# A post-norm transformer layer on 8 cores: the value bias added at the weighted values' copy, and the value tiles copied by two engines

## The chip, the cores and the metric

The kernel is one program for all 8 cores of one Trainium2 chip. Each core has its own TensorE (PE, matrix products), VectorE (DVE), ScalarE (ACT), GpSimd (POOL) and SyncE (SP, which here only starts DMAs). The metric is the device time of the slowest core in microseconds (us). No core waits for another: every core has its batch, its half of the heads and its rows of the output.

## The reference

```python
# x: (4, 1024, 128); 16 heads of 64
q = einsum('bse,hde->bhsd', x, Wq) + bq;  k, v alike with (Wk, bk), (Wv, bv)
scores = where(causal, -inf, q @ k.T / 8)
att = softmax(scores) / 8
z = einsum('bhst,bhtd->bhsd', att, v)       # then z.reshape(b, s, h * dh) @ proj
x = layernorm(x + z @ proj)
x = layernorm(x + ffn(x))                   # 16 routed experts, top 2, and a shared one
```

The rows of `att` sum to 1/8. So adding `bv` to every row of `v` and adding `bv / 8` to every row of `z` give the same `z`.

## The kernel before, in words

A core takes one batch and 8 heads, as four pairs of heads (n = 0 to 3). A pair has 8 tiles of 128 queries; g counts tiles over all pairs (32 in all), and a **turn** is one tile and one head, so there are 64 turns. The order of work is written out by hand: each engine has its own loop over turns, and semaphores tie the loops together. Every engine does its instructions strictly in the order in which its loop issues them.

In a turn PE turns older probabilities (`transposes`, turn - 4), computes new scores (`scores`), multiplies probabilities and values (`weighted_values`, from turn 8 on), and does one of the shared uses of a PSUM bank that `M_AT[turn]` names: values, later query and key projections, and so on. DVE takes row maxima (L932), ACT takes exponentials (L806), DVE reciprocals (L938), POOL scales the probabilities (L354). After the transposes ACT and DVE each copy one half of `ps_t` to `pt` (`copy_probs`, L781 and L783).

The **values** of all 8 heads come first: tile t = 0 to 7 (128 rows of x by 512 columns, three matmuls each, L474) in turns 0, 1, 2, 3, 4, 5, 5, 6. Even tiles use the bank `ps_m`, odd ones `ps_z`. DVE's `take_values` (L928) of a tile stands in DVE's loop at the start of the turn after; it adds the bias `bv`, which the host has spread over 128 rows (128 x 512, 256 KB, loaded on SP's queue, L298), and writes `v`. It counts `m_freed` up. PE waits on `m_freed` before it fills a bank again, tile t waiting for tile t - 2.

The **weighted values** of the first two query tiles (L606, turn 8) need both halves of `pt` and all 8 value tiles: `if n == 0: pe.wait_ge(m_freed, M_OF["v", QT - 1] + 1)`. ACT's `take_z` (L819) then copies `ps_z`, which holds z with the columns of two heads on its 128 partitions, to `zt`, 16 times in all. `sg`, the buffers of the expert stage's silu, reuse the tile `bv` once the values are done.

Of the kernel before, what the change touches and what calls it, by code (L numbers as in the profile page):

```python
# [20 lines left out]
ALU = mybir.AluOpType  # L21
# [4 lines left out]
P = 128  # L26
# [8 lines left out]
QT = S // P  # L35
# [67 lines left out]
M_OF = {use: i for i, use in enumerate(M_USES)}  # L103

# [26 lines left out]
def layer(nc, d, out):  # L131
    with ExitStack() as ctx:
# [21 lines left out]
        bv = sb("bv", [P, HCOLS])  # L154
# [57 lines left out]
        sg = [bv[:, 0:CHUNK], bv[:, CHUNK:2 * CHUNK], raw[:, NT * CHUNK:(NT + 1) * CHUNK]]  # L212
# [10 lines left out]
        bias_in, wv_in, wqk_in, bv_in = sem("bias_in"), sem("wv_in"), sem("wqk_in"), sem("bv_in")  # L223
# [9 lines left out]
        m_filled, m_hi, m_freed = sem("m_filled"), sem("m_hi"), sem("m_freed")  # L233

# [56 lines left out]
        with nc.Block() as block:  # L291
            @block.sync
            def _(sp):
# [4 lines left out]
                sp.dma_start(bv[:, :], d["b_v"]).then_inc(bv_in, 16)  # L298
                sp.dma_start(wqk_raw[:, :, P:HCOLS], d["w_qk"][:, :, P:HCOLS]).then_inc(wqk_in, 16)

                def swap_heads(n, chunk):

                    if n > 1:
                        sp.wait_ge(scores_done, 2 * QT * (n - 1) + 2 * HALF + 1)
                    sp.wait_ge(m_freed, M_OF["qk", n, 2 * chunk + 1] + 1)
# [164 lines left out]
            def _(pe):  # L470
# [51 lines left out]
                def scores_of_pair(g, heads=(0, 1)):  # L522

                    n, qt = divmod(g, QT)
                    w = (qt + 1) * P
                    hi, lo = qk[:, n % 2, 0], qk[:, n % 2, 1]
                    rows = [slice(0, DH), slice(DH, P)]
                    at_least(pe, exp_done, 2 * g - 2 if qt > 0 else 2 * g + heads[-1] - 1)
                    pe.wait_ge(m_freed, M_OF["qk", n, 1] + 1)
                    for i, (x, y) in enumerate(((hi, hi), (hi, lo), (lo, hi))):  # L530
                        for h in heads:
                            nc.tensor.matmul(score_tile(g, h), x[rows[h], 0, qt * P:(qt + 1) * P],  # L532
                                             y[rows[h], 1, 0:w], start=i == 0, stop=False)
                    if g == 0:
                        pe.wait_ge(consts, 1)
                    for version in range(2):
                        for h in heads:
                            hide_future(score_tile(g, h)[:, w - P:w], h, version)

                def scores_of_head(g, h):  # L540
# [8 lines left out]
                    if qt == HALF:  # L549
                        pe.wait_ge(m_freed, M_OF["qk", n, 3] + 1)  # L550
                        pe.wait_ge(swapped, 64 * (n + 1))
# [18 lines left out]
                def transposes(g, h):  # L570
# [5 lines left out]
                    if u == 0:  # L576

                        pe.wait_ge(m_freed, M_OF["qk", 0, 3] + 1)
# [13 lines left out]
                def weighted_values(gm, part):  # L592

                    n, m = divmod(gm, MT)
                    if part == 0:
# [3 lines left out]
                        if n == 0:  # L599
                            pe.wait_ge(m_freed, M_OF["v", QT - 1] + 1)  # L600
# [42 lines left out]
                def shared(use):  # L643

                    if use == ("qk", 1, 0):
                        pe.wait_ge(m_freed, M_OF["v", QT - 1])
                    elif use[0] != "v":
                        pe.wait_ge(m_freed, M_OF[use])
                    elif use[1] >= 2:
                        pe.wait_ge(m_freed, M_OF[use] - 1)  # L650
# [14 lines left out]
                def gate_up(q):  # L665
# [7 lines left out]
                    elif k == 0:  # L673
                        pe.wait_ge(m_freed, M_OF["xT", NPAIR - 1] + 1)
# [7 lines left out]
                def expert_weights(c, k):  # L682

                    if k == 1:
                        pe.wait_ge(m_freed, M_OF["wT", c] + 1)
                        pe.wait_ge(sel_steps, 2)
# [99 lines left out]
            def _(act):  # L786
# [22 lines left out]

                def take_z(gm):  # L810
# [8 lines left out]
                    nc.scalar.copy(dst, src).then_inc(z_done, 1)  # L819
# [21 lines left out]
                def silu(q):  # L841
                    if q < EARLY:
                        act.wait_ge(m_freed, M_OF["gu", q] + 1)
# [8 lines left out]
                act.dma_start(bqk[:, :, :], d["b_qk"]).then_inc(bias_in, 16)  # L852

# [56 lines left out]
            def _(dve):  # L910
# [13 lines left out]
                def take_values(t):  # L924
                    dve.wait_ge(m_filled, M_OF["v", t] + 1)
                    if t == 0:
                        dve.wait_ge(bv_in, 16)
                    nc.vector.tensor_tensor(v[:, t, :], v_bank(t), bv[:, :], ALU.add).then_inc(m_freed, 1)  # L928
# [12 lines left out]
                def first_moments(n):  # L941
# [5 lines left out]
                    at_least_apart(dve, m_freed, M_OF["out", n] + 1, passed_dve)  # L947
# [17 lines left out]
                def gate_logits(c):  # L965
# [4 lines left out]
                    dve.wait_ge(m_freed, M_OF["logits", c] + 1)  # L970
# [98 lines left out]
                for chunk, x_in in enumerate((x_in0, x_in1)):  # L1069
# [124 lines left out]
```

## Time and profile before

| what | us |
|---|---|
| time, median of 3 runs (lowest, highest) | 181.95 (180.9, 182.97) |
| time of the profiled execution | 181.71 |
| span of its slowest core, core 0 | 180.1 |
| spans of the other cores | 178.0 to 180.0 |
| PE busy in core 0's span | 162.0 (90%) |
| DVE, ACT, POOL busy | 121.2, 104.6, 82.6 |

The rows come from core 0 of the profiled execution. Its time is 1.61 us more than its span: that part lies ahead of the first instruction and behind the last one. The ends of PE's instructions are modelled and its matmuls overlap, so the distance from one start to the next says more than a duration.

### The profile page before, as it was taken

What the parts mean: (1) busy time and instruction counts of PE and PEld (TensorE: products, weight loads), DVE (VectorE), ACT (ScalarE), POOL (GpSimd) and SP (SyncE); (2) the same over time, 40 slices, a digit from 0 to 9 for tenths busy, and PEclk for the clock granted to TensorE, in tenths of its full rate; (3) what the DMA queues carried; (4) which work ended last, traced back from release to release, by engine and by line L of the source; (5) the groups of instructions that cost most, each with busy time, mean ns of one, the idle gap of its engine ahead of it and who ended that gap; (6) DMA issues with size and microseconds to landing.
All of it is one profiled execution on the core that took longest, in us unless ns stands there. A gap on an engine that the chain in (4) does not pass through costs nothing.

```text
span 180.1 us, 5382 instructions; the slowest of 8 cores (178.0 to 180.1 us)
## 1 busy us (share of the span) xinstructions
PE 162.0 (90%) x1668; PEld 118.9 (66%) x1668; DVE 121.2 (67%) x316; ACT 104.6 (58%) x250; POOL 82.6 (46%) x126
## 2 busy tenths in 40 slices
PE   5679998999999899999989999999999996898790
PEld 2346576667567766765776666678677785797690
DVE  1488978886747688574778858576884615448853
ACT  3543488785758478665846866585698805026200
POOL 7499334443725345422443578979677000100303
PEclk9999999999999999999999999999999998799998
DMA  5849983203608000370720018040000004000000
GB/s 106 232 95 233 275 303 85 71 0 78 159 13 206 21 4 0 63 177 0 172 69 0 4 36 197 5 118 5 0 4 0 4 14 102 2 0 4 18 15 29
DMA packets 15323, 13.13 MB, mean 73 GB/s; under 512 B 9280, under 2 KB 11200, under 8 KB 15296
## 3 DMA queue, kind: packets, MB, share of 16 engines
q1 hardware_dynamic: 13952, 12.27, 27.4%
q10 hardware_dynamic: 1344, 0.53, 1.1%
q8 instruction: 14, 0.23, 0.5%
q14 instruction: 13, 0.11, 0.2%
HBM read 4.14 MB, written 0.26 MB: 24 GB/s over the span
## 4 chain that ended last, share of the span: by engine, by line
PE 76%; issue 6%; DVE 5%; ACT 4%; DMA 3%; POOL 2%; ACTq 1%; SPq 1%; POOLq 0%; DVEq 0%
PE ps_z L606 20%; PE ps_t L586 12%; PE ps_s L554 10%; PE ps_m L474 9%; PE ps_s L532 6%; PE ps_m L618 5%; PE ps_s L474 4%; PE ps_t L707 3%; DMA raw<-w_v 3%; ACT probs L806 2%; PE ps_s L517 2%; PE ps_z L474 1%; DVE negmax L932 1%; DVE qk L916 1%; POOL split L393 1%
## 5 line engine op out<-in xcount | busy, mean ns | idle before, releaser
L354 POOL TENSOR_SCALAR probs<-probs,rinv 128x128 f32<-128x128 f32 (+7 forms) x64 | 47.6, 747 | 53.4 <-DVE rinv L938 53.4
L932 DVE TENSOR_REDUCE negmax<-ps_s 128x1 f32<-128x128 f32 (+7 forms) x64 | 48.2, 753 | 13.0 <-PE ps_s L517 12.8
L806 ACT ACTIVATE probs<-ps_s,negmax 128x128 f32<-128x128 f32 (+7 forms) x64 | 47.7, 745 | 6.0 <-DVE negmax L932 5.1
L606 PE MATMUL ps_z<-pt,v 128*64 128x256 f32 (+1 forms) x320 | 38.4, 368 | 0.5 <-DVE pt L783 0.4
L781 ACT COPY pt<-ps_t 128x384 f32<-128x384 f32 (+5 forms) x48 | 23.0, 479 | 24.7 <-PE ps_t L586 24.5
L783 DVE COPY pt<-ps_t 128x384 f32<-128x384 f32 (+5 forms) x48 | 26.5, 553 | 13.9 <-PE ps_t L586 13.9
L586 PEld LDWEIGHTS ps_t<-ident,probs 64*128 64x128 f32 x576 | 23.6, 139 | 9.4 <-issue 8.1
L586 PE MATMUL ps_t<-ident,probs 64*128 64x64 f32 x576 | 28.9, 229 | 0.1
L554 PE MATMUL ps_s<-kq 64*128 64x320 f32 (+3 forms) x96 | 26.0, 376 | 1.9 <-ACT probs L806 1.8
L606 PEld LDWEIGHTS ps_z<-pt,v 128*64 128x64 f32 x320 | 20.9, 136 | 10.1 <-issue 1.8
L554 PE MATMUL ps_s<-qk 64*128 64x320 f32 (+3 forms) x96 | 26.2, 379 | 0.4 <-ACT probs L806 0.2
L441 POOL TENSOR_TENSOR veps<-mv,epst 128x1 f32<-128x1 f32 x8 | 1.5, 190 | 34.6 <-DVE mv L950 17.5
L554 PEld LDWEIGHTS ps_s<-kq 64*128 64x128 f32 x96 | 15.1, 186 | 3.0 <-issue 2.7
L554 PEld LDWEIGHTS ps_s<-qk 64*128 64x128 f32 x96 | 15.1, 186 | 2.7 <-issue 2.5
L474 PE MATMUL ps_m<-split 128*128 128x512 f32 x48 | 15.3, 427 | 0.9 <-POOL split L395 0.6
L532 PE MATMUL ps_s<-qk 64*128 64x128 f32 (+3 forms) x96 | 13.5, 346 | 0.8 <-DVE qk L916 0.6
L517 PE MATMUL ps_s<-hide 64*128 64x128 bf16 (+1 forms) x128 | 13.4, 208 | 0.0
L938 DVE RECIPROCAL rinv<-rowsum 128x1 f32<-128x1 f32 x64 | 10.0, 156 | 4.4 <-ACT probs L806 3.7
L474 PE MATMUL ps_s<-xn,split 128*128 128x256 f32 x84 | 12.1, 290 | 0.8 <-DVE probs L1034 0.8
L806 ACT ACTIVATION_READ_ACCUMULATOR probs<-ps_s,negmax 128x1 f32 x64 | 12.8, 200 | 0.0
L532 PEld LDWEIGHTS ps_s<-qk 64*128 64x128 f32 x96 | 8.8, 186 | 5.1 <-issue 4.7
L474 PEld LDWEIGHTS ps_s<-xn,split 128*128 128x128 f32 x84 | 10.6, 188 | 1.7 <-issue 1.5
(133 smaller groups left out, 209.3 us busy)
## 6 DMA issues: line engine op xcount, KB each, us to landing
kq<-qk SPq DMA_DIRECT2D x8, 512.0 KB, 6.2
kq<-qk SPq DMA_DIRECT2D x8, 256.0 KB, 3.6
raw<-w_gate_up SPq DMA_DIRECT2D x2, 512.0 KB, 7.3
zs<-zt SPq DMA_DIRECT2D x8, 128.0 KB, 2.4
zs<-pt SPq DMA_DIRECT2D x6, 128.0 KB, 2.4
pw<-proj SPq DMA_DIRECT2D x1, 512.0 KB, 7.7
wd<-w_down SPq DMA_DIRECT2D x1, 512.0 KB, 6.3
raw<-w_qk SPq DMA_DIRECT2D x1, 384.0 KB, 6.6
```

Source lines behind the costliest of these rows:

```text
L354: nc.gpsimd.tensor_scalar(row, row, rinv[:, h, g % RING:g % RING + 1], SCALE, ALU.mult, ALU.mult).then_inc(probs_done, 1)
L474: last = nc.tensor.matmul(bank, a[x], b[y], start=i == 0, stop=i == 2 and not open_end)
L517: last = nc.tensor.matmul(tile[:, first:P], hide[rows, version, 0, :], hide[rows, version, 1, first:P], start=False, stop=version == 1)
L532: nc.tensor.matmul(score_tile(g, h), x[rows[h], 0, qt * P:(qt + 1) * P], y[rows[h], 1, 0:w], start=i == 0, stop=False)
L554: nc.tensor.matmul(score_tile(g, h)[:, keys[s]], source[s][rows[s], x, 0, qt * P:(qt + 1) * P], source[s][rows[s], y, 1, keys[s]], start=i ...
L586: last = nc.tensor.transpose(ps_t[:, half, at:at + DH], probs[rows, head, g % RING, kt * P:(kt + 1) * P], ident[rows, rows])
L606: last = nc.tensor.matmul(ps_z[h * DH:(h + 1) * DH, i0 * P:2 * P], v[:, kt, cols], pt[:, h, gm % 2, kt, i0:2, :].rearrange("p i q -> p (i ...
L781: nc.scalar.copy(dst, src).then_inc(evac_act, 1)
L783: nc.vector.tensor_copy(dst, src).then_inc(evac_dve, 1)
L806: nc.scalar.activation(probs[:, h, g % RING, 0:w], score_tile(g, h), ACT.Exp, bias=negmax[:, h, g % RING:g % RING + 1], accum_out=rowsum[: ...
L932: nc.vector.tensor_reduce(negmax[:, h, g % RING:g % RING + 1], score_tile(g, h), AX.X, ALU.max, negate=True).then_inc(max_done, 1)
L938: nc.vector.reciprocal(rinv[:, h, g % RING:g % RING + 1], rowsum[:, h, g % RING:g % RING + 1]).then_inc(rinv_done, 1)
```

## The change

The bias is no longer added to v. The host gives it as 128 x 4 (`bv[:, n]` holds the 128 columns of pair n on the partitions). ACT's queue loads it behind `b_qk`, DVE scales it by 1/8 into `bvs`, and `take_z` becomes an activation (Identity) with `bvs[:, n]` as its bias instead of a plain copy. The 256 KB load on SP's queue is gone. Even value tiles are copied by DVE at the place where it added before; odd ones by ACT, in the turn after the tile's matmuls, behind that turn's exponentials. Each engine has a counter of its own (`v_act`, `v_dve`); `m_freed` no longer counts the values, and `FREED_OF` gives its new numbers.

```diff
-                sp.dma_start(bv[:, :], d["b_v"]).then_inc(bv_in, 16)
...
-                            pe.wait_ge(m_freed, M_OF["v", QT - 1] + 1)
+                            pe.wait_ge(v_act, QT // 2)
+                            pe.wait_ge(v_dve, QT // 2)
...
-                        pe.wait_ge(m_freed, M_OF[use] - 1)
+                        pe.wait_ge(v_act if use[1] % 2 else v_dve, use[1] // 2)
...
+                def take_values(t):
+                    act.wait_ge(m_filled, M_OF["v", t] + 1)
+                    nc.scalar.copy(v[:, t, :], v_bank(t)).then_inc(v_act, 1)
...
-                    nc.scalar.copy(dst, src).then_inc(z_done, 1)
+                    if gm == 0:
+                        act.wait_ge(scaled, 2)
+                    nc.scalar.activation(dst, src, ACT.Identity, bias=bvs[:, n:n + 1]).then_inc(z_done, 1)
...
+                act.dma_start(bv[:, :], d["b_v"]).then_inc(bias_in, 16)
...
-                act.wait_ge(bias_in, 16)
+                act.wait_ge(bias_in, 32)
...
                         exponentials(*divmod(turn - 1, 2))
+                    for use in M_AT.get(turn - 1, ()):
+                        if use[0] == "v" and use[1] % 2 == 1:
+                            take_values(use[1])
...
-                    nc.vector.tensor_tensor(v[:, t, :], v_bank(t), bv[:, :], ALU.add).then_inc(m_freed, 1)
+                    nc.vector.tensor_copy(v[:, t, :], v_bank(t)).then_inc(v_dve, 1)
...
-                        dve.wait_ge(bias_in, 16)
+                        dve.wait_ge(bias_in, 32)
                         nc.vector.tensor_scalar(bqs[:, :], bqk[:, 0, :], SCALE, None, ALU.mult).then_inc(scaled, 1)
+                        nc.vector.tensor_scalar(bvs[:, :], bv[:, :], SCALE, None, ALU.mult).then_inc(scaled, 1)
...
-                        if use[0] == "v":
+                        if use[0] == "v" and use[1] % 2 == 0:
                             take_values(use[1])
```

On ACT, turns 5 to 8 before: the rows are copies of transposed probabilities (`pt`), exponentials (`probs`), the first projection of pair 1 (`qk`) and the first copy of z (`zt`).

```order
L781 COPY pt<-ps_t 128x2x64 [waits t_done]
L806 ACTIVATE probs,rowsum<-ps_s,negmax 128x384 [waits max_done] x2
L781 COPY pt<-ps_t 128x2x2x64 [waits t_done]
L806 ACTIVATE probs,rowsum<-ps_s,negmax 128x512 [waits max_done,t_done]
L797 ACTIVATE qk<-ps_m,bqs 128x512 [waits m_filled]
L806 ACTIVATE probs,rowsum<-ps_s,negmax 128x512 [waits max_done,t_done]
L819 COPY zt<-ps_z 128x16x16 [waits pv_done]
```

And now, from turn 2 on, with the turns in which the first two odd tiles stand:

```order
L816 COPY v<-ps_z 128x512 [waits m_filled]
L810 ACTIVATE probs,rowsum<-ps_s,negmax 128x256 [waits max_done] x2
L816 COPY v<-ps_z 128x512 [waits m_filled]
L785 COPY pt<-ps_t 128x2x64 [waits t_done]
L810 ACTIVATE probs,rowsum<-ps_s,negmax 128x384 [waits max_done] x2
L816 COPY v<-ps_z 128x512 [waits m_filled]
L785 COPY pt<-ps_t 128x2x2x64 [waits t_done]
L810 ACTIVATE probs,rowsum<-ps_s,negmax 128x512 [waits max_done,t_done]
L816 COPY v<-ps_z 128x512 [waits m_filled]
L801 ACTIVATE qk<-ps_m,bqs 128x512 [waits m_filled]
L810 ACTIVATE probs,rowsum<-ps_s,negmax 128x512 [waits max_done,t_done]
L829 ACTIVATE zt<-ps_z,bvs 128x16x16 [waits pv_done,scaled]
```

Each odd tile's copy stands behind an exponential, and the last one (tile 7) between the seventh exponential and the projection of pair 1.

On PE, from the last value tile to the first weighted values, before:

```order
L474 MATMUL ps_z<-split 128x512 [waits m_freed]
L474 MATMUL ps_z<-split 128x512 x2
L586 MATMUL ps_t<-ident,probs 128x64 [waits probs_done,evac_act,evac_dve]
L586 MATMUL ps_t<-ident,probs 128x64 x7
L474 MATMUL ps_m<-split 128x512 [waits m_freed,wqk_split]
L474 MATMUL ps_m<-split 128x512 x2
L606 MATMUL ps_z<-pt,v 64x256 [waits probs_done,evac_act,evac_dve,m_freed]
```

And now:

```order
L477 MATMUL ps_z<-split 128x512 [waits v_act]
L477 MATMUL ps_z<-split 128x512 x2
L589 MATMUL ps_t<-ident,probs 128x64 [waits probs_done,evac_act,evac_dve]
L589 MATMUL ps_t<-ident,probs 128x64 x7
L477 MATMUL ps_m<-split 128x512 [waits m_freed,v_dve,wqk_split]
L477 MATMUL ps_m<-split 128x512 x2
L610 MATMUL ps_z<-pt,v 64x256 [waits probs_done,evac_act,evac_dve,v_act,v_dve]
```

PE's own order is the same; two of its waits now ask ACT's counter of value tiles, and the first weighted values ask both counters.

## Rows read from the trace of the kernel before

**Rows 1.** Windows: stretch, us, busy of PE, PEld, DVE, ACT, POOL, clock.

```profile
5.00:11.70 6.70, 4.13 (x24) 2.63 (x22) 4.49 (x9) 4.20 (x8) 3.85 (x6) 1.00 0.54 157
...
11.70:22.70 11.00, 10.73 (x71) 6.87 (x71) 9.40 (x25) 4.46 (x16) 7.78 (x9) 1.00 1.02 246
```

**Rows 2.** Timeline around the first weighted values: start, us, engine, line.

```profile
21.24 0.46 PE L586 MATMUL ps_t<-ident,probs 64*128 64x64 f32 x8
21.41 0.69 DVE L928 TENSOR_TENSOR v<-ps_z,bv 128x512 f32<-128x512 f32 x1
21.63 0.98 PE L474 MATMUL ps_m<-split 128*128 128x512 f32 x3
21.80 0.37 ACT L781 COPY pt<-ps_t 128x256 f32<-128x256 f32 x1 [2.03 <-PE ps_t L586]
22.02 0.41 DVE L783 COPY pt<-ps_t 128x256 f32<-128x256 f32 x1
22.07 0.69 ACT L806 ACTIVATE probs<-ps_s,negmax 128x512 f32<-128x512 f32 x1
22.65 0.20 ACT L806 ACTIVATION_READ_ACCUMULATOR probs<-ps_s,negmax 128x1 f32 x1
22.69 0.87 PE L606 MATMUL ps_z<-pt,v 128*64 128x256 f32 x8
22.74 0.69 ACT L797 ACTIVATE qk<-ps_m,bqs 128x512 fp32r<-128x512 f32 x1
```

**Rows 3.** Waits of PE: who waited for whom, us, times, longest.

```profile
PE ps_z L606 <- DVE pt L783: 0.4, 1, 0.4
```

**Rows 4.** Timeline of ACT and PE at value tiles 3 and 7.

```profile
14.12 0.19 ACT L806 ACTIVATION_READ_ACCUMULATOR probs<-ps_s,negmax 128x1 f32 x1
14.78 0.86 PE L474 MATMUL ps_z<-split 128*128 128x512 f32 x3
15.76 0.79 PE L532 MATMUL ps_s<-qk 64*128 64x384 f32 x6
...
19.58 0.19 ACT L806 ACTIVATION_READ_ACCUMULATOR probs<-ps_s,negmax 128x1 f32 x1
20.34 0.97 PE L474 MATMUL ps_z<-split 128*128 128x512 f32 x3
```

**Rows 5.** Groups by line and shape: count, busy us, mean ns, idle before.

```profile
L783 DVE COPY pt<-ps_t 128x512 f32<-128x512 f32 x12 | 8.2, 687 | 5.2 <-PE ps_t L586 5.2
L806 ACT ACTIVATE probs<-ps_s,negmax 128x256 f32<-128x256 f32 x8 | 3.8, 474 | 1.4 <-DVE negmax L932 1.3
L819 ACT COPY zt<-ps_z 128x256 f32<-128x256 f32 x8 | 3.0, 373 | 4.5 <-PE ps_z L606 4.3
L928 DVE TENSOR_TENSOR v<-ps_z,bv 128x512 f32<-128x512 f32 x4 | 2.7, 677 | 0.1
L838 ACT COPY v<-ps_m 128x512 f32<-128x512 f32 x4 | 2.3, 587 | 1.2 <-PE ps_m L474 1.0
L781 ACT COPY pt<-ps_t 128x256 f32<-128x256 f32 x4 | 1.5, 373 | 2.2 <-PE ps_t L586 2.0
L873 ACT ACT_TABLE_LOAD x1 | 1.3, 1283 | 0.0
```

**Rows 6.** Timeline at the last copy of z.

```profile
146.46 0.37 ACT L819 COPY pt<-ps_z 128x256 f32<-128x256 f32 x1 [2.48 <-PE ps_z L606]
```

**Rows 7.** Timeline of the start: bias, value weights, first values.

```profile
1.50 0.45 ACTq L852 DMA_DIRECT2D bqk<-b_qk  x1
...
7.05 0.16 DVE L1077 TENSOR_SCALAR bqs<-bqk 128x4 f32<-128x4 f32 x1
...
8.47 1.73 POOL L393 TENSOR_SCALAR split<-raw 128x512 fp32r<-128x512 f32 x1 [2.70 <-DMA raw<-w_v]
...
11.76 0.93 PE L474 MATMUL ps_m<-split 128*128 128x512 f32 x3 [0.60 <-POOL split L395]
```

**Rows 8.** DMA issues: queue, count, KB, us to landing.

```profile
bqk<-b_qk ACTq DMA_DIRECT2D x1, 4.0 KB, 3.9
```

More of the change, by code:

```diff
@@ L103 @@
 M_OF = {use: i for i, use in enumerate(M_USES)}
+FREED_OF = {use: sum(u[0] != "v" for u in M_USES[:i]) for i, use in enumerate(M_USES)}
 HIDDEN = [NT - 1] + list(range(NT - 1))
@@ L153, in layer @@
         bqs = sb("bqs", [P, NPAIR])
-        bv = sb("bv", [P, HCOLS])
+        sgs = sb("sgs", [P, 2 * CHUNK])
+        bv = sb("bv", [P, NPAIR])
+        bvs = sb("bvs", [P, NPAIR])
         pw = sb("pw", [P, HP, E])
@@ L210, in layer @@
         hid = [x[:, 0:NT * CHUNK].rearrange("p (j t) -> p j t", j=NT) for x in (raw, spent)]
-        sg = [bv[:, 0:CHUNK], bv[:, CHUNK:2 * CHUNK], raw[:, NT * CHUNK:(NT + 1) * CHUNK]]
+        sg = [sgs[:, 0:CHUNK], sgs[:, CHUNK:2 * CHUNK], raw[:, NT * CHUNK:(NT + 1) * CHUNK]]
         res = x_tok
@@ L233, in layer @@
         m_filled, m_hi, m_freed = sem("m_filled"), sem("m_hi"), sem("m_freed")
+        v_act, v_dve = sem("v_act"), sem("v_dve")
         swapped = sem("swapped")
@@ L304, in swap_heads @@
                         sp.wait_ge(scores_done, 2 * QT * (n - 1) + 2 * HALF + 1)
-                    sp.wait_ge(m_freed, M_OF["qk", n, 2 * chunk + 1] + 1)
+                    sp.wait_ge(m_freed, FREED_OF["qk", n, 2 * chunk + 1] + 1)
                     cols = slice(chunk * BANK, (chunk + 1) * BANK)
@@ L528, in scores_of_pair @@
                     at_least(pe, exp_done, 2 * g - 2 if qt > 0 else 2 * g + heads[-1] - 1)
-                    pe.wait_ge(m_freed, M_OF["qk", n, 1] + 1)
+                    pe.wait_ge(m_freed, FREED_OF["qk", n, 1] + 1)
                     for i, (x, y) in enumerate(((hi, hi), (hi, lo), (lo, hi))):
@@ L549, in scores_of_head @@
                     if qt == HALF:
-                        pe.wait_ge(m_freed, M_OF["qk", n, 3] + 1)
+                        pe.wait_ge(m_freed, FREED_OF["qk", n, 3] + 1)
                         pe.wait_ge(swapped, 64 * (n + 1))
@@ L576, in transposes @@
                     if u == 0:
-                        pe.wait_ge(m_freed, M_OF["qk", 0, 3] + 1)
+                        pe.wait_ge(m_freed, FREED_OF["qk", 0, 3] + 1)
                     at_least(pe, evac_act, u)
@@ L643, in shared @@
                 def shared(use):
[L645 to L648, printed above, removed]
+                    if use[0] != "v":
+                        pe.wait_ge(m_freed, FREED_OF[use])
+                        if use == ("qk", 1, 0):
+                            pe.wait_ge(v_dve, QT // 2)
                     elif use[1] >= 2:
-                        pe.wait_ge(m_freed, M_OF[use] - 1)
+                        pe.wait_ge(v_act if use[1] % 2 else v_dve, use[1] // 2)
                     {"qk": project, "v": values, "out": project_out, "xT": transpose_rows, "logits": logits,
@@ L673, in gate_up @@
                     elif k == 0:
-                        pe.wait_ge(m_freed, M_OF["xT", NPAIR - 1] + 1)
+                        pe.wait_ge(m_freed, FREED_OF["xT", NPAIR - 1] + 1)
                         pe.wait_ge(su_done, NT)
@@ L684, in expert_weights @@
                     if k == 1:
-                        pe.wait_ge(m_freed, M_OF["wT", c] + 1)
+                        pe.wait_ge(m_freed, FREED_OF["wT", c] + 1)
                         pe.wait_ge(sel_steps, 2)
@@ L842, in silu @@
                     if q < EARLY:
-                        act.wait_ge(m_freed, M_OF["gu", q] + 1)
+                        act.wait_ge(m_freed, FREED_OF["gu", q] + 1)
                         gate = v[:, 2 * q, 0:CHUNK]
@@ L946, in first_moments @@
                     nc.vector.tensor_tensor(x1pre[:, n, :], ps_m[:, 0:E], x_tok[:, n, :], ALU.add).then_inc(m_freed, 1)
-                    at_least_apart(dve, m_freed, M_OF["out", n] + 1, passed_dve)
+                    at_least_apart(dve, m_freed, FREED_OF["out", n] + 1, passed_dve)
                     nc.vector.bn_stats(stats[:, 0, n, :], x1pre[:, n, :]).then_inc(stats_done, 1)
@@ L1164 @@
     qk_b = np.stack([a["L0_attn_bq"], a["L0_attn_bk"]]).reshape(2, HALVES, NPAIR, P)
-    v_b = a["L0_attn_bv"].reshape(HALVES, 1, HCOLS)
+    v_b = a["L0_attn_bv"].reshape(HALVES, NPAIR, P)
     def by_tile(w):
@@ L1186 @@
             "b_qk": qk_b[:, half].transpose(2, 0, 1),
-            "b_v": np.broadcast_to(v_b[half], (P, HCOLS)),
+            "b_v": v_b[half].T,
         }
```

6 lines of the change are left out of this document (2 added, 4 removed).

## The prediction

> **What bounds the kernel now.** I read the windows first. From the first value tile to the first weighted values (11.70 to 22.70) PE is busy 10.73 of 11.00 us and DVE 9.40 [rows 1]. PE runs without gaps worth naming, so this stretch is bound by PE's own sequence, and DVE, though nearly full, costs PE little. Then I read the timeline at the end of that stretch, for that is where all eight value tiles must be there [rows 2]. PE's transposes of tile 1 start at 21.24 and end at 21.70; ACT and DVE each copy their half (21.80 and 22.02); PE projects pair 1 meanwhile (21.63); the first weighted values start at 22.69. The waits name who released them: DVE's copy to `pt` [rows 3], which ended at 22.43, 0.26 us before PE started. That copy was late because DVE first took value tile 7 (21.41 to 22.10) [rows 2]. So at this place there are two inputs, pt and v, and both came through DVE, v first.
>
> **The change part by part.**
>
> *The wait at the first weighted values.* This is the main term. PE now also waits there for ACT's copy of tile 7. In ACT's order that copy stands behind the copy of tile 1's transposes and the seventh exponential, and ACT can't start these before the transposes are there. In the trace this run of work is ACT's copy at 21.80, the exponential at 22.07, the read of its sum at 22.65, and the next instruction, the copy of pair 1's projection, at 22.74 [rows 2]. Tile 7 takes that last one's place. Its price: the trace shows no ACT copy of a value tile, but ACT copies the same bank and shape (128 x 512, PSUM to the tile `v`) on line 838 in 587 ns [rows 5]. So the copy runs from 22.74 to 23.33. From the end of a releasing instruction to the start of the released one it took 0.10 us (PE's transposes, 21.70, to ACT, 21.80) to 0.26 us (DVE's copy, 22.43, to PE, 22.69) [rows 2]. PE starts the weighted values at 23.43 to 23.59 instead of 22.69: 0.74 to 0.90 us later. What is queued behind it on PE is everything: the next scores, the next transposes, pair 1's later projections; what is queued behind tile 7 on ACT is pair 1's projection and the eighth exponential, which start about 0.6 us later and so stay ahead of the PE work that is 0.8 us later. PE holds the order, so I see nothing that gives the time back: all later work is started by PE's results, and no load or other clock of its own ends a later wait. I pass it to the end in full.
>
> ScalarE's speed at copies can be weighed here. The rows say 587 ns on ACT against 687 ns on DVE for a copy of 128 x 512 fp32 out of PSUM [rows 5]. [...]
>
> *The earlier odd tiles.* Tile 3 may use `ps_z` again when ACT has copied tile 1, behind the second exponential, whose read of the sum starts at 14.12 [rows 4]. The next instruction can start 0.09 us after such a read starts (22.65 to 22.74) [rows 2], so tile 1 is copied from 14.21 to 14.80 and PE starts tile 3 at 14.90 to 15.06 instead of 14.78. Tile 7's matmuls wait for tile 5, behind the sixth exponential (19.58): 19.67 to 20.26, so PE starts them at 20.36 to 20.52 instead of 20.34 [rows 4]. From tile 3 to the next scores there are 0.98 us (14.78 to 15.76), from tile 7 to the transposes 0.90 (20.34 to 21.24), though both follow three matmuls of one shape [rows 2, 4]; so 0.08 of the first delay is slack. What is left is 0.02 to 0.2 us at either place, one after the other; I take 0.1 for both, 0 to 0.3 as bounds.
>
> *What DVE gets back.* Four additions of 677 ns [rows 5], 2.7 us. But PE's idle time in the whole stretch is 0.27 us [rows 1], so that is all that a freer DVE can give PE ahead of the transposes, and there POOL holds some of it too. Behind the transposes DVE's copy of `pt` will be earlier, and that no longer matters because ACT's copy is the last. I take 0, with -0.27 as the bound. The four even copies cost what the additions did (687 against 677 ns) [rows 5].
>
> *The bias in the copy of z.* No row shows this activation. A pair of rows shows the step: 128 x 256 out of PSUM takes ACT 373 ns as a copy and 474 ns as an activation with a bias column (the exponential, which also sums) [rows 5]. So 0 to 0.10 us for each of 16 copies, and I take 0.10. Fifteen have cover: ACT sat idle 4.5 us ahead of eight of them [rows 5], waiting for PE, and the copies behind them wait for PE again. The last one stands on the path to the output projection, with ACT idle 2.48 us ahead of it [rows 6]: +0.10. If the cover were gone it would be 16 x 0.10 = 1.6.
>
> *The loads.* The 4 KB of `b_qk` were issued on ACT's queue at 1.50 [rows 7] and landed 3.9 us later, at 5.4 [rows 8]. The new load is issued 0.45 behind it and should land about 5.9. DVE waits for both ahead of `bqs` at 7.05 [rows 7], so 1.1 us are in hand; the extra scaling (0.16, as `bqs` took) falls into the time before the next input arrives. If the load came more than 1.1 us later than I think, the queries would be late one for one. I take 0. The 256 KB that go came behind the value weights in the same queue, and the 384 KB of the other projections move up into their place. The value weights could land a little earlier (POOL was idle 2.70 us for them and PE 0.60 us behind that [rows 7]) or, with the 128 small pieces of the new load, a little later. I take 0, with bounds -0.6 and +0.1.
>
> *Sum.* 0.82 (the middle of 0.74 and 0.90) + 0.1 + 0.1 = 1.0 us, on the profiled execution 181.71 + 1.0 = 182.71. The median of the runs is 0.24 us above that execution, so 182.95.
>
> **The rivals.**
>
> *It comes out level.* The value weights land 0.6 us or more earlier, since one load fewer stands in the queue. Then PE's first value tile starts when its scores are out of the way, 0.60 us earlier [rows 7], and with DVE's 0.27 us the sum is 1.0 - 0.87 = +0.13: 182.1. It decides at a landing 0.6 us earlier. For it: PE's wait there ends with POOL's split of these weights, which ended its own wait with that landing. Against it: the removed load is behind the weights, not ahead, and another takes its place at once.
>
> *Slower by a per cent.* The bias column is paid on PE's path at every copy of z, because the next weighted values use the same bank and wait for it: 181.95 + 0.9 + 1.6 = 184.45. It decides at whether these copies end the waits of L606. Against it: of L606 the waits show one in all, 0.4 us, and on DVE [rows 3].
>
> *Table loads.* The last two copies of z come after the silu table is loaded. If Identity is not in that table, each brings a load of 1.283 us [rows 5] and one back; at the last copy ACT's 2.48 us of idle time hide it [rows 6], at the other one does not: about +1.3, 184.25. The Trainium skill (ScalarE: Activation LUTs, The hidden batching unit) says that identity is in every table set, so by it this costs nothing; no row shows it for silu's.
>
> *The clock.* PE now stands still for about 0.9 us. If its clock fell from 2.4 to 1.2 GHz for it, a busy stretch like the 10.73 us here would lose several us. Against it: from 5.00 to 11.70 PE was idle for 2.57 of 6.70 us and the granted clock was 1.00 [rows 1].
>
> **How the numbers follow.** Forecast 0.66, level 0.13, bias on the path 0.09, table loads 0.03, clock 0.03, something unseen 0.06. A measurement of this kernel tells about 1% (1.8 us) from no change. The forecast is +0.55%, so it and the level case count as the same, less their tails; the bias, table and clock cases are slower: faster 0.04, same 0.77, slower 0.19. The range takes the level case with the bound of the runs' scatter, 181.7, up to the bias case, 184.4.
>
> **What would show it.** In the new profile PE's first weighted values should wait for ACT's copy of v (odd tile), about 0.8 us idle, and start near 23.6; that copy should read 0.58 to 0.60 us and start right behind the seventh exponential. PE's tile 3 should start 0.1 to 0.3 later. The copies of z should read 0.45 to 0.48 us, four table loads should remain, and DVE's `bqs` should not move. The prediction is wrong if the value weights land well before 8.4, if the weighted values don't wait for ACT, or if the time behind 24 us shrinks.

## The result and the profile after

The changed kernel took 184.03 us (median of 17 runs, 183.39 to 184.47), the kernel before 182.55 us in runs on the same chip: a ratio of 1.0096, 95% interval 1.0071 to 1.0121. It is slower by about 1%, some 1.75 us by the ratio. Ratios, and means over runs, leave out executions in which the cores of one die ran longer at a lower granted clock, or which were over 1.5% slower than the fastest of their kernel.

The profiled execution of the changed kernel took 184.47 us; its slowest core is core 4, with a span of 182.9 us. The start of a core varies by more than the change moves, so the eight cores were cut at the same events in their timelines and averaged. A "projection" below is line 622 (618 before the change) for the last pair.

| mean of 8 cores, us | first value tile starts | to PE's transposes of tile 1 | to the first weighted values | to the last copy of z | to the last output projection | to the end | span |
|---|---|---|---|---|---|---|---|
| before | 11.96 | 9.42 | 1.45 | 123.75 | 4.83 | 27.70 | 179.1 |
| changed | 12.26 | 9.63 | 2.54 | 123.69 | 5.54 | 28.09 | 181.8 |
| difference | +0.30 | +0.21 | +1.09 | -0.06 | +0.71 | +0.39 | +2.6 |

Two stretches carry most of it, and both are as long on every core to within 0.1 us. First the timeline of the changed kernel around the first weighted values, the place of [rows 2], on core 4:

```profile
23.33 0.46 PE L589 MATMUL ps_t<-ident,probs 64*128 64x64 f32 x8
...
23.72 0.96 PE L477 MATMUL ps_m<-split 128*128 128x512 f32 x3
...
23.89 0.38 ACT L785 COPY pt<-ps_t 128x256 f32<-128x256 f32 x1 [1.56 <-PE ps_t L589]
23.90 0.42 DVE L787 COPY pt<-ps_t 128x256 f32<-128x256 f32 x1 [0.54 <-PE ps_t L589]
...
24.37 0.69 ACT L810 ACTIVATE probs<-ps_s,negmax 128x512 f32<-128x512 f32 x1
...
24.96 0.19 ACT L810 ACTIVATION_READ_ACCUMULATOR probs<-ps_s,negmax 128x1 f32 x1
25.05 0.58 ACT L816 COPY v<-ps_z 128x512 f32<-128x512 f32 x1
...
25.52 0.70 ACT L801 ACTIVATE qk<-ps_m,bqs 128x512 fp32r<-128x512 f32 x1
...
25.88 0.87 PE L610 MATMUL ps_z<-pt,v 128*64 128x256 f32 x8 [1.19 <-ACT v L816]
```

DVE's half of `pt` is there at 24.32. The weighted values start at 25.88, 0.25 us after ACT has copied tile 7. PE's waits name the same releaser:

```profile
PE ps_z L610 <- ACT v L816: 1.2, 1, 1.2
```

The row of [rows 3] is no match for it. The kernel before has its one long wait of L606 120 us further on, on core 0:

```profile
142.91 0.65 PE L606 MATMUL ps_z<-pt,v 128*64 128x256 f32 x4 [0.38 <-DVE pt L783]
```

At its first weighted values PE went on 0.08 us after the end of its own projection (22.61 to 22.69 in [rows 2]).

The second place is the end of z, which answers to [rows 6]. First the changed kernel's timeline there, then its DMA issues (count, KB, median us to landing), then the projection and the same issues in the kernel before (core 0):

```profile
149.50 0.48 ACT L829 ACTIVATE pt<-ps_z,bvs 128x256 f32<-128x256 f32 x1 [2.33 <-PE ps_z L610]
...
150.11 1.58 ACTq L291 DMA_DIRECT2D zs<-pt  x2
...
155.05 2.71 PE L622 MATMUL ps_m<-pw,zs 128*128 128x128 f32 x12 [0.26 <-DMA zs<-pt]
```

```profile
zs<-pt SPq DMA_DIRECT2D x6, 128.0 KB, 3.0
...
zs<-pt ACTq DMA_DIRECT2D x2, 128.0 KB, 3.8
```

```profile
151.30 3.02 PE L618 MATMUL ps_m<-pw,zs 128*128 128x128 f32 x14
```

```profile
zs<-pt SPq DMA_DIRECT2D x6, 128.0 KB, 2.4
...
zs<-pt ACTq DMA_DIRECT2D x2, 128.0 KB, 3.2
```

The copy of z is 0.10 us longer, as the change makes it. But the transfer that follows it, whose code the change doesn't touch, takes 0.6 us longer, on both queues. These two are the 0.71 us.

The groups by shape (count, busy us, mean ns, idle before) answer to [rows 5]:

```profile
L829 ACT ACTIVATE zt<-ps_z,bvs 128x256 f32<-128x256 f32 x8 | 3.8, 476 | 4.6 <-PE ps_z L610 4.4
...
L940 DVE COPY v<-ps_m 128x512 f32<-128x512 f32 x4 | 2.8, 691 | 1.3 <-PE ps_m L477 1.1
...
L816 ACT COPY v<-ps_z 128x512 f32<-128x512 f32 x4 | 2.3, 577 | 0.0
...
L913 ACT ACT_TABLE_LOAD x1 | 1.3, 1283 | 0.0
```

There are four such table loads, and none of them at line 829. The start, which answers to [rows 7, 8], is not what it was. Timeline and DMA issues of core 4:

```profile
1.51 0.44 ACTq L862 DMA_DIRECT2D bqk<-b_qk  x1
...
1.98 0.52 ACTq L863 DMA_DIRECT2D bv<-b_v  x1
...
9.13 0.17 DVE L1089 TENSOR_SCALAR bqs<-bqk 128x4 f32<-128x4 f32 x1 [2.52 <-DMA bv<-b_v]
9.21 0.16 DVE L1090 TENSOR_SCALAR bvs<-bv 128x4 f32<-128x4 f32 x1
```

```profile
bqk<-b_qk ACTq DMA_DIRECT2D x1, 4.0 KB, 3.4
bv<-b_v ACTq DMA_DIRECT2D x1, 2.0 KB, 7.1
```

The 2 KB land 7.1 us after their issue (5.0 to 7.1 on the eight cores), and DVE stands 2.52 us for them. On the mean of the cores the scaling starts at 7.88 instead of 6.94 us. The 0.30 us at the first value tile are no more than the scatter: the cores lie between 11.09 and 12.67 us before and between 11.67 and 13.64 after.

Last, the windows of 150 to 160 us (us, busy of PE, PEld, DVE, ACT, POOL, clock, DMA share, GB/s), first core 4 of the changed kernel, then core 4 of the one before:

```profile
150.00:160.00 10.00, 7.24 (x48) 6.65 (x46) 3.89 (x12) 2.42 (x5) 0.33 (x2) 0.83 0.24 52
```

```profile
150.00:160.00 10.00, 8.11 (x66) 7.76 (x67) 5.51 (x18) 1.86 (x4) 0.76 (x2) 1.00 0.13 29
```

A granted clock of 0.83 over this stretch means that TensorE was at the lower of its two levels, 1.2 GHz, for about a third of it. Before, two of eight cores had that; in this execution of the changed kernel all eight. On a core that has it, the stretch from the last projection to the end takes some 1.5 us more: before, 28.77 and 28.81 us against 27.32 to 27.34 on the other six.

### The profile page after: what moved, and what is told of

The parts are those of the page before. It is cut to its first block, busy times and chain, and to the rows that moved or that the text cites. A ratio compares the mean times of both kernels' runs of the same rounds, so it can differ in the third digit from the quotient of the medians.

```text
span 182.9 us, 5388 instructions; the slowest of 8 cores (180.9 to 182.9 us)
## 1 busy us (share of the span) xinstructions
PE 164.8 (90%) x1668; PEld 120.4 (66%) x1668; DVE 119.2 (65%) x313; ACT 107.9 (59%) x254; POOL 83.2 (45%) x126
## 4 chain that ended last, share of the span: by engine, by line
PE 75%; DMA 6%; ACT 6%; issue 5%; DVE 4%; ACTq 1%; POOL 1%; SPq 0%; POOLq 0%; DVEq 0%
PE ps_z L610 20%; PE ps_t L589 11%; PE ps_s L557 9%; PE ps_m L477 8%; PE ps_s L535 6%; PE ps_m L622 5%; PE ps_s L477 5%; DMA raw<-xT 4%; ACT probs L810 3%; PE ps_t L711 3%; DMA zs<-pt 2%; PE ps_s L520 2%; PE ps_z L477 2%; DVE negmax L944 1%; DVE qk L930 1%
```

## The experiments

The theory after this profile: the loss is the wait for ACT's tile 7, the slower transfer of z, and the late small load. The rival: one of these is all of it, the others are hidden or move with it. The stretches of all kernels, cut and averaged as above, with the cores that had the lower clock between 150 and 160 us. Each ratio is to runs of the kernel before on the same chip; the last column is the span averaged over all eight cores and all runs of a kernel (4 to 17 of each, more of the kernel before), which scatters less than the slowest core:

| kernel | to first value tile | to transposes | to weighted values | to last z | to projection | to the end | cores at low clock | ratio to before (95%) | mean span, all runs |
|---|---|---|---|---|---|---|---|---|---|
| before | 11.96 | 9.42 | 1.45 | 123.75 | 4.83 | 27.70 | 2 | 1 | 179.3 |
| changed | 12.26 | 9.63 | 2.54 | 123.69 | 5.54 | 28.09 | 8 | 1.0096 (1.0071 to 1.0121) | 181.3 |
| before_gap64 | 12.20 | 9.48 | 1.45 | 123.68 | 5.47 | 28.00 | 4 | 1.0052 (1.0017 to 1.0088) | 180.0 |
| after_pad448 | 11.87 | 9.69 | 2.55 | 123.81 | 4.93 | 27.21 | 3 | 1.0055 (1.0022 to 1.0088) | 180.3 |
| after_v7_dve | 11.83 | 9.95 | 1.56 | 123.88 | 5.57 | 27.54 | 4 | 1.0061 (1.0028 to 1.0093) | 180.3 |
| after_bias_late | 11.49 | 10.13 | 2.55 | 124.38 | 5.58 | 27.56 | 4 | 1.0190 (1.0128 to 1.0252) | 182.0 |
| after_pad_v7 | 12.32 | 9.74 | 1.56 | 123.91 | 4.95 | 27.42 | 3 | 0.9983 (0.9948 to 1.0019) | 179.6 |
| bias_alone | 12.34 | 9.49 | 1.45 | 124.14 | 4.95 | 27.38 | 2 | 0.9997 (0.9962 to 1.0032) | 179.5 |
| after_act16 | 12.40 | 9.64 | 2.34 | 124.09 | 5.55 | 27.61 | 5 | 1.0113 (1.0052 to 1.0175) | 181.6 |
| after_dve1 | 12.14 | 9.79 | 2.55 | 124.08 | 5.55 | 27.26 | 3 | 1.0113 (1.0056 to 1.0171) | 181.6 |
| pad_v7_ownwait | 12.04 | 9.49 | 1.56 | 124.27 | 4.98 | 27.09 | 2 | 1.0033 (1.0002 to 1.0065) | 179.9 |
| before_act16 | 12.27 | 9.41 | 1.45 | 123.81 | 4.82 | 27.57 | 3 | 1.0011 (0.9976 to 1.0047) | 179.1 |

**Where the tiles lie.** The 2048 bytes per partition of the broadcast bias stay as the tile `sgs`, and `bv` and `bvs` come on top. They hold 16 bytes each; they are counted here as 32 each, and no run prints addresses. By that count all tiles behind them, `pt`, `zt` and `zs` among them, lie 64 bytes further on. before_gap64 gives the kernel before the same shift, by the edit below; after_pad448 is the changed kernel with 112 in the place of 16, which fills the shift up to 512 bytes.

```diff
+        gap = sb("gap", [P, 16])
         pw = sb("pw", [P, HP, E])
```

> The kernel before, with an unused tile of 64 bytes a partition ahead of the output projection's weights, so that every tile behind it (pt, zt, zs among them) stands 64 bytes further on, as it does in the changed kernel. Nothing else differs. Theory of the address: the last copy of z to the last output projection takes 5.4 us as in the changed kernel (5.53, of which 0.10 is the longer copy) and not 4.83, its DMAs land 3.8 us after issue and not 3.2, and PE's clock falls behind 150 us on most cores and not on two of eight; slower by 0.6 to 1.4 us. Theory of the bias: the activation, or the loads around it, made z's way longer; then all of this stays as before, 4.83 and 3.2, and the time is the same.

> The changed kernel with an unused tile of 448 bytes a partition at the same place: with the 64 bytes that the change added, the tiles behind it are 512 bytes further on than before. Theory of the address: z's way to the last output projection goes back to 4.93 us (4.83 and 0.10 for the copy), its DMAs to 3.2 us, most cores keep PE's clock, and the time falls by 0.6 to 1.4 us against the changed kernel, to about 183.0. Theory of the bias: still 5.5 and 3.8, no change. The wait of the first weighted values (2.55 us from the transposes of tile 1) stays under both.

The shift alone, with no instruction changed, makes the transfer of z as slow as in the changed kernel, and filling it up makes it fast again. The DMA issues of before_gap64, then of after_pad448:

```profile
zs<-pt ACTq DMA_DIRECT2D x2, 128.0 KB, 3.8
```

```profile
zs<-pt ACTq DMA_DIRECT2D x2, 128.0 KB, 3.2
```

The stretch to the projection is 5.47 and 4.93 us, and each ratio moves by some 0.4 to 0.5%. The clock did not follow as expected: of before_gap64 only four cores had the lower one.
**The wait for tile 7.** after_v7_dve gives tile 7 to DVE; ACT keeps tiles 1, 3 and 5.

```diff
-                        if use[0] == "v" and use[1] % 2 == 1:
+                        if use[0] == "v" and use[1] % 2 == 1 and use[1] < QT - 1:
...
-                        if use[0] == "v" and use[1] % 2 == 0:
+                        if use[0] == "v" and (use[1] % 2 == 0 or use[1] == QT - 1):
...
-                            pe.wait_ge(v_act, QT // 2)
-                            pe.wait_ge(v_dve, QT // 2)
+                            pe.wait_ge(v_act, QT // 2 - 1)
+                            pe.wait_ge(v_dve, QT // 2 + 1)
```

> The changed kernel with value tile 7 copied by VectorE, at the place where it added to it before; tiles 1, 3 and 5 stay with ScalarE. Theory of the wait: from the transposes of tile 1 to the first weighted values 1.45 us again and not 2.55, the idle time of 1.1 us ahead of them gone, 1.1 us off the time, about 182.9. Rival: ScalarE is held up there anyway (its exponential behind the copy of tile 1 started 0.2 us later than before), then the interval stays above 1.7 us and less than 0.9 us comes back. z's way stays 5.5 us.

The weighted values start 1.56 us after the transposes instead of 2.54, and no longer wait for ACT. Core 4:

```profile
23.16 0.42 DVE L787 COPY pt<-ps_t 128x256 f32<-128x256 f32 x1
...
23.94 0.62 PE L610 MATMUL ps_z<-pt,v 128*64 128x256 f32 x3 [0.20 <-issue]
```

PE stands 0.20 us there, 0.36 us after the end of DVE's copy, and waits for nothing that the profile shows ("issue"); so 0.1 us over the expected 1.45 is left. The 0.98 us are not given back in the 123.88 us that follow. Between the two ratios lie 0.35%, or 0.64 us, with intervals of 0.3% on either side; the mean span over all runs falls by 1.0 us, as the wait did. In the profiled execution the stretch to the transposes came out 0.32 us longer, for two cores stood at 10.7 to 10.8 us instead of 9.5. On both TensorE's granted clock was 0.84 in that stretch, that is, it was at 1.2 GHz for about a third of it. Core 4, then core 2, which had the full clock:

```profile
11.56:22.38 10.82, 10.81 (x58) 6.86 (x58) 6.22 (x19) 4.98 (x16) 7.15 (x8) 0.84 1.04 252
```

```profile
11.55:21.06 9.51, 9.51 (x58) 5.91 (x59) 6.46 (x19) 4.93 (x16) 7.14 (x8) 1.00 1.03 243
```

**Both together.** after_pad_v7 has the edits of after_pad448 and after_v7_dve.

> The changed kernel with two of its side effects undone: tile 7 is copied by VectorE, not ScalarE, and the tiles behind the bias stand again at the places that they had before. If the two effects are separate terms of the loss, their gains add: 2.54 to 1.56 us from the transposes of tile 1 to the first weighted values, 5.54 to 4.9 us from the last copy of z to the last output projection, and of the ratio 1.0096 some 0.004 for each goes, which leaves 1.000 to 1.004 (182.5 to 183.3 us), the rest being the wait for the bias load. If instead the drop of the granted clock near 150 us decides the end, the two gains do not add and the ratio stays near 1.006.

(In this kernel and the next the tiles stand 512 bytes behind the old places, not at them, with the old alignment.) The gains add: 1.56 and 4.95 us, and the ratio is 0.9983, level with the kernel before. The mean spans say the same: 2.0 us over the kernel before with both terms, 1.0 with either one undone, 0.2 to 0.3 with both. So hardly anything of the loss is left, and the clock's drop is at three cores of the profile, not eight.

**The bias alone.** bias_alone is the changed kernel, padded, with all eight value tiles copied by DVE.

```diff
-                    for use in M_AT.get(turn - 1, ()):
-                        if use[0] == "v" and use[1] % 2 == 1:
-                            take_values(use[1])
...
-                        if use[0] == "v" and use[1] % 2 == 0:
+                        if use[0] == "v":
...
-                            pe.wait_ge(v_act, QT // 2)
-                            pe.wait_ge(v_dve, QT // 2)
+                            pe.wait_ge(v_dve, QT)
...
-                            pe.wait_ge(v_dve, QT // 2)
+                            pe.wait_ge(v_dve, QT - 1)
...
-                        pe.wait_ge(v_act if use[1] % 2 else v_dve, use[1] // 2)
+                        pe.wait_ge(v_dve, use[1] - 1)
```

> The bias part of the change alone: all eight value tiles are copied by VectorE, the bias is added in ScalarE's copy of z, its small load is there, and the tiles behind it stand at the places that they had before. The theory that the loss lies in the split of the value tiles, the moved tiles and the load gives 1.45 us from the transposes of tile 1 to the first weighted values, 123.7 us from there to the last copy of z, 4.9 us to the last output projection, and 1.000 to 1.003. The rival, that ScalarE's longer copies of z cost something at every group, gives 0.1 us for each of sixteen, some 1.6 us: 125.3 us in the middle and a ratio near 1.009.

The interval is 1.45 us as before, and the stretch to the projection 4.95 against 4.83: the one uncovered copy costs its 0.12 us. The ratio is 0.9997. The middle is 124.14 us, 0.4 more than before; that is not the rival's 1.6. It comes in steps, near 57 and 91 us, and the experiments on the place of an instruction show what such steps come from.

**The load of the bias.** after_bias_late issues it on SP's queue, just ahead of `swap_heads(0, 0)`, and scales it in DVE's fourth turn; the two waits on `bias_in` go back to 16.

```diff
+                sp.dma_start(bv[:, :], d["b_v"]).then_inc(bv_in, 16)
...
-                act.dma_start(bv[:, :], d["b_v"]).then_inc(bias_in, 16)
...
-                        nc.vector.tensor_scalar(bvs[:, :], bv[:, :], SCALE, None, ALU.mult).then_inc(scaled, 1)
...
+                    if turn == 3:
+                        dve.wait_ge(bv_in, 16)
+                        nc.vector.tensor_scalar(bvs[:, :], bv[:, :], SCALE, None, ALU.mult).then_inc(scaled, 1)
```

> The changed kernel with the small bias load moved to SyncE's queue, behind the weights, and its scaling to VectorE's turn 3, so that nothing at the start waits for it. Theory of the load: the 128 small pieces and the wait for them cost the start 0.3 us on average (first value tile at 12.26 us over the cores against 11.96 before); the first value tile goes back to about 12.0 on average and the time falls by 0.3 us. Rival: the cores' starts scatter by this much anyway (11.09 to 12.67 before, 11.67 to 13.64 after); then the mean stays at 12.2 or above and the time is the same.

The query bias is scaled at 6.77 us again and the first value tile starts at 11.49, yet the kernel is slower than any other here. Two things show in the trace. On four cores the scaling itself, in front of DVE's next maximum, took 1.6 to 1.85 us instead of 0.16; this is core 4:

```profile
14.67 1.84 POOL L412 TENSOR_TENSOR split<-raw,split 128x768 fp32r<-128x768 f32 x1
14.84 1.70 DVE L1100 TENSOR_SCALAR bvs<-bv 128x4 f32<-128x4 f32 x1
16.45 0.41 DVE L944 TENSOR_REDUCE negmax<-ps_s 128x1 f32<-128x256 f32 x1
```

On these four cores it started behind the start of that POOL instruction and ended 0.02 to 0.03 us after it, so DVE stood until POOL was done, and the stretch to the transposes is 10.7 to 10.8 us on them, against 9.5. On the other four it started ahead of it, as on core 3:

```profile
14.89 0.16 DVE L1100 TENSOR_SCALAR bvs<-bv 128x4 f32<-128x4 f32 x1
14.96 1.83 POOL L412 TENSOR_TENSOR split<-raw,split 128x768 fp32r<-128x768 f32 x1
```

And the middle is 0.65 to 0.7 us longer, on all cores at the same two places, near 91 and 123 us, where nothing touches the bias. At the first of them DVE's maximum starts late after PE's scores. The changed kernel and then after_bias_late, both core 5:

```profile
90.65 0.16 DVE L950 RECIPROCAL rinv<-rowsum 128x1 f32<-128x1 f32 x1
91.69 0.96 DVE L944 TENSOR_REDUCE negmax<-ps_s 128x1 f32<-128x768 f32 x1 [0.87 <-PE ps_s L520]
```

```profile
89.93 0.16 DVE L950 RECIPROCAL rinv<-rowsum 128x1 f32<-128x1 f32 x1
91.32 0.96 DVE L944 TENSOR_REDUCE negmax<-ps_s 128x1 f32<-128x768 f32 x1 [1.23 <-PE ps_s L521]
```

The chain of waits puts 0.40 us there down to "issue" (0.04 in the changed kernel): DVE waited for nothing that the profile shows.

**The place of an instruction in its engine's program.** What the two have in common is that instructions stand one or more places further down. The wait for tile 7 holds such a case too: the forecast had the seventh exponential 0.27 us behind the start of the copy before it, as in [rows 2], and it came after 0.48. So two kernels only shift the changed one: after_act16 by sixteen satisfied waits on ACT while it is idle (the loop below), after_dve1 by one on DVE (the turn).

```diff
+                for _ in range(16):
+                    act.wait_ge(zeroed, 1)
                 act.wait_ge(w0_in, 16)
...
+                    if turn == 3:
+                        dve.wait_ge(scaled, 2)
                     early_lo = turn % (2 * QT) == QT
```

> The changed kernel with sixteen more waits on ScalarE, on a semaphore that is already there, ahead of its first split, where it stands idle for 3 us. They only push all later instructions of ScalarE sixteen places further down its program. If the late start of the seventh exponential (0.48 us after the start of the copy of tile 1 instead of 0.27) belongs to that place in the program, the gap moves elsewhere: 0.27 us again, and 2.33 us from the transposes of tile 1 to the first weighted values. If it belongs to the exponential's own conditions, it stays: 0.48 and 2.54 us. The time itself should be that of the changed kernel or up to 0.3 us less, ratio 1.006 to 1.011.

> The changed kernel with one more wait on VectorE in the fourth turn, on a semaphore that is long there. The kernel with the late bias load lost 0.65 us between the first weighted values and the last copy of z, at two places far from the bias, where VectorE's maximum started 0.37 us late with nothing in the profile that it waited for. If one instruction more ahead of these places is the cause, this kernel loses the same there: 124.35 us instead of 123.7, and a ratio near 1.013. If the load or the scaling of the bias was the cause, it stays 123.7 us and the ratio 1.0096.

The first fits exactly: 0.27 us again, and 2.34 us. ACT of after_act16, core 4:

```profile
21.41 0.38 ACT L785 COPY pt<-ps_t 128x256 f32<-128x256 f32 x1 [1.56 <-PE ps_t L589]
21.68 0.69 ACT L810 ACTIVATE probs<-ps_s,negmax 128x512 f32<-128x512 f32 x1
22.27 0.20 ACT L810 ACTIVATION_READ_ACCUMULATOR probs<-ps_s,negmax 128x1 f32 x1
22.36 0.59 ACT L816 COPY v<-ps_z 128x512 f32<-128x512 f32 x1
```

But its middle grew by 0.40 us, and the ratio gained nothing: it has gaps elsewhere now, as at this copy to `pt` on core 5, which starts 0.3 us sooner after ACT's copy of z in the changed kernel:

```profile
86.67 0.37 ACT L785 COPY pt<-ps_t 128x256 f32<-128x256 f32 x1 [0.24 <-issue]
```

after_dve1 (core 5) has the late maximum, with nothing of the bias moved:

```profile
90.81 0.96 DVE L944 TENSOR_REDUCE negmax<-ps_s 128x1 f32<-128x768 f32 x1 [1.23 <-PE ps_s L520]
```

Its middle is 124.08 us, 0.39 more, not the 0.65 that was expected: only the place near 91 us belongs to DVE's shift. Near 123 us the chain of after_bias_late has gaps of 0.32 and 0.39 us on ACT, whose program there is one instruction shorter; that part was not tested by itself.

**The load once more.** pad_v7_ownwait is after_pad_v7 with the load where the change put it, but a semaphore of its own, waited for after x is split.

```diff
-                act.dma_start(bv[:, :], d["b_v"]).then_inc(bias_in, 16)
+                act.dma_start(bv[:, :], d["b_v"]).then_inc(bv_in, 16)
...
-                act.wait_ge(bias_in, 32)
+                act.wait_ge(bias_in, 16)
...
-                        dve.wait_ge(bias_in, 32)
+                        dve.wait_ge(bias_in, 16)
...
-                        nc.vector.tensor_scalar(bvs[:, :], bv[:, :], SCALE, None, ALU.mult).then_inc(scaled, 1)
+                dve.wait_ge(bv_in, 16)
+                nc.vector.tensor_scalar(bvs[:, :], bv[:, :], SCALE, None, ALU.mult).then_inc(scaled, 1)
```

> The kernel with tile 7 on VectorE and the tiles behind the bias aligned as before, and now the load of the value bias has a semaphore of its own, which VectorE waits for only after the second half of x is split, just ahead of its scaling. If the load is what holds the scaled query bias from 6.95 back to 8.0 us, that comes back to 6.7 to 7.0 us, the first value tile from 12.3 to some 12.0 us on the mean of the cores, and the ratio goes from 0.998 to 0.996 or 0.997. Rival: the load then holds VectorE at the bias of the values instead, one step later, and the first value tile stays at 12.3 us, with the ratio where it was, 0.998 to 1.001. One more wait on VectorE may cost some 0.4 us near 90 us, as it did in the changed kernel.

The query bias is scaled at 6.63 us instead of 8.03, so the load was what held it. The first value tile starts at 12.04 instead of 12.32, but two kernels without the late load, before_gap64 and before_act16, came out at 12.20 and 12.27, so a gain there is not shown. The middle grew to 124.27 us with the one wait more, at a place near 57 us and not near 90, and the ratio is 1.0033 where 0.996 to 0.997 was expected.

**The same shift in the kernel before.**

> The kernel before with sixteen more waits on ScalarE ahead of its first split, and nothing else. If the place of an instruction in its engine's program decides where gaps of some 0.3 us without a releaser fall, whatever the change, stretches of this kernel move too: the 123.75 us from the first weighted values to the last copy of z by 0.2 to 0.5 us either way, or the 1.45 us from the transposes of tile 1 to the first weighted values by 0.2, with no instruction but the waits changed; ratio 0.997 to 1.004. If such gaps belong to the change alone, both stretches stay within 0.1 us of the kernel before.

The edit is that of after_act16. Both stretches stay within 0.1 us (1.45 and 123.81), as the second theory had it. Yet a gap did move. ACT's eighth exponential starts 0.57 us after the start of the copy ahead of it instead of 0.78 (from 22.74 in [rows 2]), on all eight cores, and no PE work waited for the 0.21 us. The kernel before, then before_act16, both core 0:

```profile
23.52 0.69 ACT L806 ACTIVATE probs<-ps_s,negmax 128x512 f32<-128x512 f32 x1
```

```profile
22.47 0.69 ACT L797 ACTIVATE qk<-ps_m,bqs 128x512 fp32r<-128x512 f32 x1
23.04 0.70 ACT L806 ACTIVATE probs<-ps_s,negmax 128x512 f32<-128x512 f32 x1
```

The tail moved as well: on cores with the full clock it took 27.0 us instead of 27.3. That the place matters is thus shown at two places of the changed kernel, the exponential and the maximum, and at one of the kernel before.

The traces of all twelve kernels say more. From 8 us on, ACT and DVE stand idle 264 times for more than 0.2 us with no semaphore to end it, all cores together. Counted in the order of the trace, with waits and DMA issues, 256 of these stand ahead of an engine's 60th, 188th, 316th, 444th or 572nd instruction, places that lie 128 apart. The other eight are one place of after_act16, line 918, on each core. ACT's 60th instruction is the wait ahead of the late exponential in the changed kernel, and the eighth exponential itself in the kernel before; DVE's 316th is the late maximum in after_dve1 and after_bias_late. So what a shift costs depends on which instruction it brings to such a place, and on whether other work covers it there.

## Why the prediction was right or wrong

It said slower by 1.0 us, 182.95; measured were 184.03 us, a rise of 1.75 us by the ratio. Direction and main mechanism held; the sum was too small, by these steps. That 184.03 stays below 184.4, the upper end of the range, is luck: that end was set for the bias case, which did not come.

*The wait at the first weighted values* was foreseen in place, order and releaser, and under-sized: forecast 0.74 to 0.90 us, measured 1.09 (2.54 against 1.45). Piece by piece on core 4: from the start of the copy of tile 1 to the copy of tile 7 forecast 0.94, measured 1.16 (23.89 to 25.05); the copy 0.587 and 0.58; to PE 0.10 to 0.26 and 0.25. The whole excess lies in the late exponential, and where that gap was shifted away (after_act16) the wait cost 2.34 - 1.45 = 0.89 us, inside the forecast. Reusing the spacing of [rows 2] for a program whose instructions moved was the fault; in the kernel before, such a gap stood one exponential later. The prediction also read [rows 3] as this place, but that wait stands at 142.91 us, and before the change PE stood no more than 0.08 us here. The sum doesn't suffer, for it starts from 22.69, when PE went on.

*The pass to the end in full* held: 123.69 against 123.75 us in the middle, and 0.98 us of it came back at the same place, and stayed, with tile 7 on DVE.

*The earlier odd tiles*, 0.1 us with 0 to 0.3 as bounds, came out at 0.21, with what DVE gave back included. The cores differ by as much, so this only says that nothing large was missed. DVE gave back nothing that could be seen.

*The loads, taken at 0,* failed. The prediction gave the 2 KB about the 3.9 us of the 4 KB ahead of them [rows 8], so that 1.1 us were in hand. They took 5.0 to 7.1 us, and the scaling that was said not to move went from 6.94 to 7.88. "One for one" is not borne out: against 0.94 us at the scaling stand 0.30 at the first value tile, within the scatter. So a step failed here, but no loss of time by it is shown.

*The bias in the copy of z* held in size, 476 ns against 373, and in cover: one copy of sixteen costs, 0.12 us by bias_alone. The Trainium skill (ScalarE: Activation LUTs, What ACT_TABLE_LOAD costs) gives about 93 ns for each per-partition operand of an activation; the trace's step is 103 ns, bias operand and operation together.

*What the sum had no term for* is the largest miss: an exchange of tiles moved the tiles behind it, by 64 bytes as counted above, and z's last transfer took 0.6 us more. before_gap64 shows that alone. The prediction looked at instructions, waits and transfers, and at no addresses.

*The rivals.* Neither the level case (the first value tile was not earlier), nor the bias on PE's path, nor table loads came. The clock rival came at another place than it named: not in the stretch behind the new wait, but near 150 us, on eight cores instead of two. Over all runs a mean granted clock of a core below 0.992 tells nearly the same (in the twelve profiles it picks all 43 cores that were low there, and 4 of the other 53). By it 79% of the cores of the changed kernel had the drop, 57% with the tiles aligned, 67% with tile 7 on DVE, 42% with both, and 29% in bias_alone; of the kernel before 34% on one chip and 27% on another, of before_gap64 39% on the first. So the slow transfer alone hardly brings it, and what does stays open.

## What to carry to other kernels

When a change adds or drops a tile, compare the start addresses of all tiles behind it: 64 bytes cost a transfer of 256-byte pieces 0.6 us of 3.2 here, as much as many an instruction. When a copy is moved to another engine, ask what is queued ahead of it there at its last consumer: tile 7 alone cost 1.09 us, and the three odd tiles before it some 0.2 together. And a small load isn't early because it is small: 2 KB landed 5.0 to 7.1 us after their issue here and held back a scaling by 0.9 us, although no loss of time by it was shown.

## What the runs showed of the hardware

Gaps of 0.2 to 0.4 us that wait for nothing in the profile stand at fixed places of an engine's program, the same on all eight cores, and move when instructions that do nothing are put ahead of them, in the kernel before as in the changed one. Differences of 0.3% between two versions of this kernel can be no more than that, either way: the same sixteen waits gave 0.21 us at one place, and the middle lost 0.40. The gaps come every 128 instructions of ACT's and DVE's programs, in 256 of 264 cases. Why they do is open: the DMA queues of the profiles carry packets of the kind "instruction" (on core 4 of the changed kernel 13 with 0.11 MB on one queue), so a step from one loaded block of instructions to the next would fit, but no run tests it.

A short DVE instruction can stand for a long one of POOL: the scaling of 128 x 4 values took 1.6 to 1.85 us instead of 0.16 where it started just behind the start of POOL's 1.84 us, and ended with it.

ACT copied 128 x 512 fp32 out of PSUM in 577 ns, DVE in 691. And with the full clock the tail behind the last projection takes 26.6 to 26.9 us in the changed kernel's versions with the split, against 27.3 before, a gain of some 0.5 us that nothing in the change foretold. Sixteen waits alone gave 0.3 of it in the kernel before (before_act16), so it may be of the same kind as the gaps; that was not followed up.
